# Rope scores on four 64x64 tiles, and score banks split by even and odd heads

**Trace summary.** One profiled execution on the slowest core, in us unless ns is written; L12 is line 12 of the kernel. 1 busy time (PEld: TensorE's weight loads), 2 busy tenths in 40 slices (PEclk: granted clock), 3 DMA queues, 4 the chain that ended last, 5 costly groups with the idle time before them and its releaser, 6 DMA issues. The chain is left out here.

```text
span 1953.5 us, 26867 instructions
## 1 busy us (share of the span) xinstructions
PE 1851.0 (95%) x9384; PEld 1429.0 (73%) x9384; DVE 943.3 (48%) x1589; ACT 627.5 (32%) x1088; POOL 716.1 (37%) x525
## 2 busy tenths in 40 slices
PE   6799999999999999999999997999999999999996
PEld 4576776767677677776777776888888888888884
DVE  4566656656665565656432575233424242333321
ACT  4333333333333333323323212333333333333331
POOL 1232212323231232223100014556656574757563
PEclk9999999999999999999999998999999999999998
DMA  7000101001010100102023114214303330422011
GB/s 254 22 1 17 49 5 59 0 23 42 13 52 5 46 13 16 48 5 70 6 91 112 66 61 153 78 34 137 65 21 86 107 64 0 129 86 43 2 19 22
DMA packets 68533, 103.83 MB, mean 53 GB/s; under 512 B 12305, under 2 KB 29457, under 8 KB 68497
## 3 DMA queue, kind: packets, MB, share of 16 engines
q1 hardware_dynamic: 53568, 76.92, 12.0%
q0 software_dynamic: 7200, 16.78, 4.8%
q10 hardware_dynamic: 7728, 9.65, 1.4%
HBM read 78.16 MB, written 25.17 MB: 53 GB/s over the span
## 5 line engine op out<-in xcount | busy, mean ns | idle before, releaser
L1860 DVE CAST hh<-hid 128x512 fp32r<-128x512 f32 x128 | 92.3, 721 | 453.8 <-ACT hid L1805 453.8
L1730 POOL TENSOR_TENSOR w1l<-w_raw,w1h 128x512 fp32r<-128x512 f32 x112 | 185.1, 1653 | 153.6 <-ACT w1h L1797 153.5
L441 POOL TENSOR_TENSOR prob<-prob,rinv 128x512 f32<-128x512 f32 x64 | 66.8, 1043 | 465.3 <-DVE rinv L702 465.3
L95 PE MATMUL bank_o<-Mh,mix_h 128*128 128x512 f32 x512 | 212.4, 415 | 2.3 <-DVE mix_l L673 1.4
L95 PE MATMUL e_h<-xh,w1h 128*128 (+1 forms) x512 | 203.7, 398 | 5.6 <-POOL w1l L1730 5.6
L97 PE MATMUL bank_o<-Mh,mix_l 128*128 128x512 f32 x512 | 203.2, 397 | 0.0
L96 PE MATMUL bank_o<-Ml,mix_h 128*128 128x512 f32 x512 | 202.9, 396 | 0.0
L96 PE MATMUL e_h<-xl,w1h 128*128 (+1 forms) x512 | 202.8, 396 | 0.0
L97 PE MATMUL e_h<-xh,w1l 128*128 (+1 forms) x512 | 202.7, 396 | 0.0
L95 PE MATMUL e_y<-w2h,hh 128*128 128x512 f32 x512 | 201.2, 393 | 0.0
L96 PE MATMUL e_y<-w2l,hh 128*128 128x512 f32 x512 | 200.7, 392 | 0.0
(11 more groups left out here) (303 smaller groups left out, 3555.6 us busy)
## 6 DMA issues: line engine op xcount, KB each, us to landing
w_raw<-in_W_dram SPq DMA_DIRECT2D x56, 512.0 KB, 4.4
stage<-in_x_dram SPq DMA_DIRECT2D x8, 1024.0 KB, 6.0
x_res<-in_x_dram SPq DMA_DIRECT2D x32, 256.0 KB, 2.7
out_dram<-x_res SPq DMA_DIRECT2D x32, 256.0 KB, 2.0
flat_dram<-flat_sb ACTq DMA_DIRECT2D x32, 256.0 KB, 2.0
rows<-out_dram SPq DMA_DIRECT2D x4, 1024.0 KB, 5.3
stage<-in_W_dram SPq DMA_DIRECT2D x8, 512.0 KB, 5.6
x_res<-out_dram SPq DMA_DIRECT2D x3, 1024.0 KB, 5.3
```

The source lines that it names most:

```text
L95: nc.tensor.matmul(out, ah, bh, start=start and n == 0, stop=False)
L441: nc.gpsimd.tensor_tensor(prob[:, i % 2, :, :], prob[:, i % 2, :, :], rinv[:, :].unsqueeze(2).to_broadcast([P, HB, C]), ALU.mult).then_inc ...
L1730: nc.gpsimd.tensor_tensor(w1l[:, k, :, :], w1_at(pair, chunk), w1h[:, k, :, :].bitcast(F32), ALU.subtract).then_inc(S["w1_lo"], 1)
L1860: nc.vector.tensor_copy(hh[:, k, :], hid[:, k, :]).then_inc(S["h_hi"], 1)
```

**Timings so far.**

| | before |
|---|---|
| device time, median of 3 runs | 1959.88 us (1956.38 to 1960.11) |
| span of the profiled execution | 1953.5 us |
| PE busy | 1851.0 us, 95% |
| PE weight loads busy | 1429.0 us, 73% |
| VectorE busy | 943.3 us, 48% |
| GpSimd busy | 716.1 us, 37% |
| ScalarE busy | 627.5 us, 32% |
| granted TensorE clock, tenths | 9 in 38 of 40 slices, 8 in two |

**Computes.**

```python
h = x @ WA + bA
kv_lat, q_lat = split(h, 2, -1)                 # 128 features each
kRt = rope(h @ WB + bB)                         # 64 features, one for all heads
qRt = rope(h @ WC + bC).reshape(b, t, 16, 64)   # 64 features a head
q = (q_lat @ WUQ).reshape(b, t, 16, 128)
k = (kv_lat @ WUK).reshape(b, t, 16, 128)
scores = (q . k + qRt . kRt) * (128 + 64) ** -0.5
attn = softmax(where(causal, scores, -inf))     # 64 x 64 for each head
out = attn @ v, then @ WZ + bZ
```

**Patch.** The rope keys are kept once, the same 64 features on both halves of the partitions (`k_rope`, 512 columns), instead of in zero-padded blocks (`kblk`, 1024 columns). Each rope matmul of 128 rows, 64 weight columns and 128 moving columns becomes two of 64 rows, 64 weight columns and 64 moving columns, one for each head of a pair. Even heads gather in one bank and odd heads in another, both banks filled by the same step, 256 columns of each. The absorbed part therefore becomes four matmuls of 256 columns in place of two of 512. The two score banks were used in turn by successive steps; now every step uses both, so a step's matmuls wait for the evacuation of the step just before it. Scores lie by even and odd heads up to the exponential, which puts the heads back in order. The GpSimd cosine of the keys covers 512 columns and not 1024, and the VectorE sum one instruction of 128 partitions and not two of 64.

```diff
@@ -54,7 +54,7 @@
 
 TABLES = {
     "always": {"ident": P, "ones": P, "part": 1},
-    "attend": {"mask": C, "cosq": NU * C, "sinq": NU * C, "cosk": 2 * C, "sink": C},
+    "attend": {"mask": NU // 2 * C, "cosq": NU * C, "sinq": NU * C, "cosk": C, "sink": C},
     "route": {"before": P, "iota": P, "adapter": 1, "tile": NT, "fold": NE, "trial": CANDS * TRIALS},
 }
 
@@ -73,9 +73,9 @@
     trial = np.array([c << (BITS * (TRIALS - 1 - i)) for i in range(TRIALS) for c in range(1, CANDS + 1)], np.int32)
     return {
         "ident": np.eye(P), "ones": np.ones((P, P)), "part": p[:, None],
-        "mask": np.where(np.arange(C)[None] <= (p % C)[:, None], 0.0, MASKED),
+        "mask": np.tile(np.where(np.arange(C)[None] <= (p % C)[:, None], 0.0, MASKED), (1, NU // 2)),
         "cosq": np.concatenate([c for c, _ in pairs], 1), "sinq": np.concatenate([s for _, s in pairs], 1),
-        "cosk": np.concatenate([cosk * (p[:, None] // DR == h) for h in range(2)], 1), "sink": sink,
+        "cosk": cosk, "sink": sink,
         "before": p[:, None] < p[None], "iota": np.broadcast_to(p[None], (P, P)), "adapter": p[:, None] // RANK,
         "tile": np.broadcast_to(np.arange(NT)[None], (P, NT)),
         "fold": p[:, None] % NE == np.arange(NE)[None],
@@ -332,7 +332,7 @@
 
         x_cond = K["stage"]
         x_res = K["x_res"]
-        kblk = K["kblk"]
+        k_rope = K["k_rope"]
 
 
         region = nc.sbuf_base
@@ -356,7 +356,7 @@
         mix_h = sb("mix_h", [P, 2, 2, UB, P], F32R)
         mix_l = sb("mix_l", [P, 2, 2, UB, P], F32R)
         bank_p = [bank("bank_p0"), bank("bank_p1")]
-        bank_s = [bank("bank_s0"), bank("bank_s1")]
+        bank_s = ctx.enter_context(nc.psum_tensor("bank_s", [P, 2, 512], F32))
         bank_t, bank_o = bank("bank_t"), bank("bank_o")
         bank_m = [bank("bank_m0"), bank("bank_m1")]
 
@@ -423,10 +423,10 @@
 
             def keys_cos(g):
                 pool.wait_ge(S["raw_ev"], g * NR + 1)
-                nc.gpsimd.tensor_tensor(kblk[:, :, :, :],
-                                        raw[:, :].rearrange("p (b t) -> p b t", b=GB).unsqueeze(2).to_broadcast([P, GB, 2, C]),
-                                        K.parts["cosk"].rearrange("p (h t) -> p h t", h=2).unsqueeze(1).to_broadcast(
-                                            [P, GB, 2, C]), ALU.mult).then_inc(S["cos_ev"], 1)
+                nc.gpsimd.tensor_tensor(k_rope[:, :].rearrange("p (b t) -> p b t", b=GB),
+                                        raw[:, :].rearrange("p (b t) -> p b t", b=GB),
+                                        K.parts["cosk"].unsqueeze(1).to_broadcast([P, GB, C]),
+                                        ALU.mult).then_inc(S["cos_ev"], 1)
 
             def q_cos(g, u):
                 pool.wait_ge(S["raw_ev"], g * NR + u + 2)
@@ -523,7 +523,8 @@
 
             def exps(g, i):
                 act.wait_ge(S["sub_ev"], g * STEPS + i + 1)
-                nc.scalar.activation(prob[:, i % 2, :, :], score[:, :, :], ACT.Exp).then_inc(S["exp_ev"], 1)
+                nc.scalar.activation(prob[:, i % 2, :, :].rearrange("p (u h) t -> p h u t", h=2),
+                                     score[:, :, :].rearrange("p (h u) t -> p h u t", h=2), ACT.Exp).then_inc(S["exp_ev"], 1)
 
             def prob_transposed(g, i):
                 act.wait_ge(S["pt_mm"], g * STEPS + i + 1)
@@ -654,11 +655,8 @@
                 dve.wait_ge(S["lat_ev"], g * 2 + 2)
                 turn(r, K.parts["sink"])
                 dve.wait_ge(S["cos_ev"], r + 1)
-                for h in range(2):
-                    rows = slice(h * DR, (h + 1) * DR)
-                    last = nc.vector.tensor_tensor(kblk[rows, :, h, :], kblk[rows, :, h, :],
-                                                   swapped[rows, :].rearrange("p (b t) -> p b t", b=GB), ALU.add)
-                last.then_inc(S["rope_done"], 1)
+                nc.vector.tensor_tensor(k_rope[:, :], k_rope[:, :], swapped[:, :], ALU.add
+                                        ).then_inc(S["rope_done"], 1)
 
             def queries_rope(g, u):
                 r = g * NR + 1 + u
@@ -682,9 +680,9 @@
                 dve.wait_ge(S["s_mm"], n)
                 if not first:
                     dve.wait_ge(S["exp_ev"], n - 1)
-                nc.vector.scalar_tensor_tensor(out=score[:, :, :],
-                                               in0=bank_s[i % 2][:, :].rearrange("p (h t) -> p h t", h=HB), scalar=SCALE,
-                                               in1=K.parts["mask"].unsqueeze(1).to_broadcast([P, HB, C]),
+                nc.vector.scalar_tensor_tensor(out=score[:, :, :].rearrange("p (h u) t -> p h (u t)", h=2),
+                                               in0=bank_s[:, :, 0:UB * C], scalar=SCALE,
+                                               in1=K.parts["mask"].unsqueeze(1).to_broadcast([P, 2, UB * C]),
                                                op0=ALU.mult, op1=ALU.add).then_inc(S["score_ev"], 1)
                 dve.wait_ge(S["score_ev"], n)
                 nc.vector.tensor_reduce(rmax[:, :], score[:, :, :], AX, ALU.max).then_inc(S["max_ev"], 1)
@@ -881,17 +879,20 @@
                     pe.wait_ge(S["ka_ev"], g * NH + HB * (hb + 1))
                     pe.wait_ge(S["rope_done"], g * NR + 1 + UB * (hb + 1))
                 if not first:
-                    pe.wait_ge(S["score_ev"], g * STEPS + i - 1)
+                    pe.wait_ge(S["score_ev"], g * STEPS + i)
                 half = [slice(j * C, (j + 1) * C) for j in range(2)]
                 tok = [slice((2 * n + j) * C, (2 * n + j + 1) * C) for j in range(2)]
-                for j in range(2):
-                    nc.tensor.matmul(bank_s[i % 2][half[j], :], q32[:, tok[j]], kabs[:, :, tok[j]],
-                                     start=True, stop=False)
+                for h in range(2):
+                    for j in range(2):
+                        nc.tensor.matmul(bank_s[half[j], h, 0:UB * C].rearrange("p (u t) -> p u t", u=UB), q32[:, tok[j]],
+                                         kabs[:, :, tok[j]].rearrange("p (u h) t -> p h u t", h=2)[:, h, :, :],
+                                         start=True, stop=False)
                 for u in range(UB):
-                    for j in range(2):
-                        last = nc.tensor.matmul(bank_s[i % 2][half[j], u * P:(u + 1) * P], q_rope[:, u, tok[j]],
-                                                kblk[:, 2 * n + j, :, :].rearrange("p h t -> p (h t)"),
-                                                start=False, stop=u == UB - 1)
+                    for h in range(2):
+                        rows = slice(h * DR, (h + 1) * DR)
+                        for j in range(2):
+                            last = nc.tensor.matmul(bank_s[half[j], h, u * C:(u + 1) * C], q_rope[rows, u, tok[j]],
+                                                    k_rope[rows, tok[j]], start=False, stop=u == UB - 1)
                 last.then_inc(S["s_mm"], 1)
 
             def prob_transpose(g, i):
@@ -950,7 +951,7 @@
                 for h in range(HB):
                     keys_absorbed(0, h)
                 scores(0, 0, first=True)
-                scores(0, 1, first=True)
+                scores(0, 1)
                 kv_tokens(0)
 
             def body(g, more):
@@ -2006,7 +2007,7 @@
             K.update(bA=eb("bA", [P, 2]), bC=eb("bC", [P, NU]), bB=eb("bB", [P, 1]), bZ=eb("bZ", [P, T]),
                      fside=eb("fside", [NSUB, C]), subj=eb("subj", [NSUB, B], I32),
                      sel=eb("sel", [NSUB, B]),
-                     colsum=eb("colsum", [P, 2]), kblk=eb("k_blocks", [P, GB, 2, C]))
+                     colsum=eb("colsum", [P, 2]), k_rope=eb("k_rope", [P, GT]))
             W = dict(WAh=eb("WAh", [P, TC, 2 * L], F32R), WAl=eb("WAl", [P, TC, 2 * L], F32R),
                      WCh=eb("WCh", [P, 2, DR * NH], F32R), WCl=eb("WCl", [P, 2, DR * NH], F32R),
                      WBh=eb("WBh", [P, 2, 2, DR], F32R), WBl=eb("WBl", [P, 2, 2, DR], F32R),
```

**Forecast.** TensorE was taken to bound the attention, busy nearly all the time with short waits for rope tiles. From 1960 us, -24 (rope) + 6 (absorbed part, tile shape) - 12 (chain) = -30 us; forecast 1932 us, range 1912 to 1962.

**Effect.** The edit saved 1.3% of the run time.

The changed kernel took 1929.57 us, median of four runs (1927.72 to 1935.55), against 1958.63 us before: a ratio of 0.987, 95% interval 0.985 to 0.989, or 29 us less. The forecast was 1932 us in 1912 to 1962. The profiled execution has a span of 1925.6 us, PE is busy for 1825.1 us of it in place of 1851.0.

What follows compares the result with a forecast made beforehand.

Steps and rivals of the forecast that it cites:

- Four tiles would run abreast: Rope score matmuls on TensorE: four 64x64 tiles at once halve the streaming and save up to 0.5 us a step; 24 us counted.
- The alternative that put the kernel at 2021 us: Rope matmuls: weight loads set 65 ns for each of 32 records, 67 us more, less 6; chance of slower 0.15.
- the one at 1954 us with 33 ns: Rope matmuls: an in-between pace of 33 ns a record leaves only the chain's 12 us less 6; no separate chance given.
- The absorbed part would lose 3 us and the change of tile shape as much: Score steps on TensorE: eight absorbed records at about 140 ns lose 0.05 us a step, tile-shape change similar; together 6 us.
- That the tiles' gain would reach the end: Whole kernel: the sum took the rope matmuls' -24 us and the +6 us in full into the kernel's time.
- The chain, 12 us counted: Rope keys' cosine and VectorE sum: about 2.3 us a group shorter, 1.5 counted as gain, 12 us in all.
- The shared banks would cost nothing: Score banks: evacuation must end before the next step, but transposes and mix lie between; nothing counted.

**Why the forecast held, and which of its steps did not.**

The main cause of the measured 29 us is not the tensor engine's new tiles. It is the shorter chain of work that makes the rope keys: with the keys' cosine over 512 columns and one sum, and the old matmuls kept (they then read the wrong pairs of keys, so this tells the time alone), the kernel took 1928.1 us against 1956.0, ratio 0.9866. With the new 64x64 matmuls and banks but the old key blocks it took 1960.6 us, ratio 1.0025. The two effects, -28 and +5 us, add up to the 23 us that the whole change gave beside them on the same chip (1933.0 against 1956.0); the first measurement had 29.

**The time, 1932 us forecast, 1929.6 measured: held, but by luck, since two errors cancelled.** The sum was -24 us for the rope matmuls, +6 for the absorbed ones and the change of tile shape, -12 for the chain, -30 in all. Measured: matmuls and banks together about +5, where -18 was counted, and the chain -28.

**Four tiles would run abreast, saving 24 us: right for the engine.** The rope group's busy time fell from 66.8 to 44.5 us. With all rope matmuls on one half of the rows, which leaves two tiles abreast and the odd heads without their own rope part, it took 73.5 us and the kernel 1953.8. The alternative that put the kernel at 2021 us, weight loads setting a pace of 65 ns a record, fell with it, as did the one at 1954 us with 33 ns: 44.5 us over 2048 records is 22 ns.

**The absorbed part would lose 3 us and the change of tile shape as much: too little.** In one step of each trace, from the first absorbed matmul of a step to its first rope matmul it is 1.02 us where it was 0.91, some 7 us over 64 steps; from the first rope matmul to the next instruction it is 0.62 where it was 0.97, 22 us less. The matmuls' own gain is thus about 15 us. Eight rounds of 64x64 tiles at 0.055 us each would be 0.44 us of the 0.62; eight rounds of the old shape at 0.11 us were 0.88 of the 0.97. What remains lies behind the last round and went from 0.09 to 0.18 us a step, an estimated 6 us where 3 were counted. The Trainium skill, "TensorEngine Tiling (Array Packing)", section Tiling Modes, says that a change of tiling mode drains the engine, which would look like this; no run measured the drain by itself.

**That the tiles' gain would reach the end: the step that failed.** Where the sum counted -18 us for matmuls and banks, they cost 5 us. Two costs ate the gain that the sum had no term for.
- Code. TensorE's loop body over the groups has 80 matmuls more after the change, which leave 160 records more and as many weight loads. Instructions are now loaded anew after each jump back: 79 packets on the instruction queue instead of 23, and six idle stretches of about 1.5 us in the middle of a step, with no semaphore to wait for. Writing TensorE's loop out removed them (10.6 us of idle time fell to 1.5). It gave 7 us with the changed kernel (1933.0 to 1925.7), 13 us where TensorE's waits were also filled with other work (1913.7 to 1900.5), 16 us with the tiles on the old key blocks (1960.6 to 1944.1), and nothing with the kernel before (ratio 0.9995). The Trainium skill, "Runtime: NRT & Kernel Launch", section Instruction fetch mechanics, says that instructions come in blocks of 16 KiB; 1.29 MB in 79 packets agrees. It calls the crossing from block to block mostly hidden, but warns that a taken branch to code outside the loaded window forces a load before work can go on; the six stops, each shortly behind a jump back, agree with that.
- The mix, the product of probabilities and values. It follows the scores and needs the transposed probabilities and the freed mix tiles. Shorter scores cover these less, and its idle time rose from 1.4 to 5.1 us, 4 of the 15 us saved; with the rope matmuls slowed to two tiles abreast it was 0.0.

What stays, 15 - 4 = 11 us, is what the runs without repeated code loads show: 1912.0 us with the old matmuls against 1900.5 with the tiles where the waits were filled, and 1944.1 against 1954.7 us with the old key blocks.

The traces show the same group by group. Among groups without a stretch at the low clock, from one start of the keys' cosine to the next, the tiles took 1.44 us off in each of three pairs with no code loaded again: 115.17 to 113.73 us with the long chain, 112.56 to 111.12 with the short one, 110.65 to 109.21 with the waits filled. Keeping the loop with the tiles put some 1.8 us back (111.12 to 112.94), so that tiles and loop together lose. The short chain took 2.6 us off in each case (115.17 to 112.56, 113.73 to 111.12).

**The chain, 12 us counted, 28 measured: under-sized.** The term was 1.5 us a group; a group at full clock became 2.6 us shorter, 21 us over eight. TensorE's waits for the raw tiles account for 16 us of this (42.3 to 26.4). The term also left out the clock. In the kernel before, three waits within 6 us were followed in every second group by about 3 us at 1.2 GHz; such a group took 116.7 us, its neighbours 115.2, and four such stretches are about 6 us. With the short chain alone every group between the first and the last took 112.6 us at full clock. The groups between the slow ones had nearly the same waits, and stretches at the low clock come and go from kernel to kernel: the changed kernel's trace has two inside the groups at full run, that of the written-out one five. What their pattern depends on was not settled.

**The shared banks would cost nothing: right.** The kernel before with that wait alone took 1953.1 us, ratio 0.9986, and the waits it caused sum to 0.8 us, as they do in the changed kernel.

**What to carry to other kernels.**

When an engine is 95% busy, still follow the chain that its few waits hang on: shortening two instructions off that engine gave 28 us here, while cutting the engine's own work by an estimated 15 us gave nothing (1960.6 against 1956.0 us) as long as the longer loop was loaded again in each pass, and 11 us once it was written out (1944.1 against 1954.7). Before splitting matmuls into smaller tiles in a loop, compare the instruction queue's packets before and after; if they rise with each pass, write the loop out or shorten the body. Filling the places where the engine waits with work that is already due was worth more than the tiles: it took the written-out changed kernel from 1925.7 to 1900.5 us, where the tiles are worth some 11.

**What the runs showed of the hardware.**

- Four tiles of 64x64 in float32 with 64 columns take a new set of records every 0.055 us, two of 128x64 with 128 columns every 0.11 us. Over all score steps the pace was 22 ns a record with four tiles abreast and 36 ns with two (44.5 and 73.5 us for 2048).
- A loop body that was loaded once (23 packets in the whole run) was loaded again after each jump back once it had grown by 320 records, matmuls and weight loads together (79 packets), and TensorE stood still for 1.3 to 1.6 us each time in the changed kernel's trace. The size at which this begins was not searched for.
- Waits of 1.8, 0.3 and 1.5 us in a stretch of 6 us were followed by some 3 us at 1.2 GHz, costing 1.5 us of the group's time beyond the waits themselves (116.7 against 115.2 us); nearly the same waits in the next group were not.
